# Attention scores over a behaviour sequence: order of the first loads, a copy shared by two engines, and two fewer filler matmuls

## The diff under test

Both halves of layer 1's weights are asked for sooner: on SyncE's queue behind the targets alone, ahead of the projection and the first quarter of the sequence; on ScalarE's queue first, ahead of the projection's rows for the positions and the positions. Quarter 0 is copied out of PSUM by two engines, its first pair by VectorE and its second by ScalarE, with a semaphore of its own, for which layer 1's first matmul and the second product wait. The fillers ahead of quarter 0's transposes are two in place of four.

```diff
+        s_half = sem("second_pair_copied_by_scalar")
...
             sp.dma_start(tgt_sb[:, :, :], tgt_v).then_inc(s_tgt, 16)
+            sp.dma_start(w1_sb[0:D, :, :], w1.rearrange("(n d) h -> d n h", d=D)).then_inc(s_w1, 16)
             sp.dma_start(proj_t2[:, :, :], proj_w[0:D, :].unsqueeze(1).to_broadcast([D, 2, D])).then_inc(s_proj, 16)
             load_first(sp, 0)
-            sp.dma_start(w1_sb[0:D, :, :], w1.rearrange("(n d) h -> d n h", d=D)).then_inc(s_w1, 16)
...
+            act.dma_start(w1_sb[D:2 * D, :, :], w1.rearrange("(n d) h -> d n h", d=D)).then_inc(s_w1, 16)
             act.dma_start(proj_p2[:, :, :], proj_w[D:D + POS, :].unsqueeze(1).to_broadcast([POS, 2, D]))\
                .then_inc(s_pos, 16)
             act.dma_start(pos_t[:, :], pos_emb.rearrange("s j -> j s")).then_inc(s_pos, 16)
-            act.dma_start(w1_sb[D:2 * D, :, :], w1.rearrange("(n d) h -> d n h", d=D)).then_inc(s_w1, 16)
...
+            act.wait_ge(s_lifted, 1)
+            nc.scalar.activation(quad_columns(0)[:, 1, :, :], lifted_columns(0)[:, 1, :, :], ACT.Copy).then_inc(s_half, 1)
             act.wait_ge(s_pset, U_MM)
...
                 if u == 0:
                     pe.wait_ge(s_x1, x1_count(0))
+                    pe.wait_ge(s_half, 1)
...
-            warm(4, pL2[2])
+            warm(2, pL2[2])
             lift_quad(0)
...
                 for p in (2 * u, 2 * u + 1):
+                    if p == 1:
+                        dve.wait_ge(s_half, 1)
...
             dve.wait_ge(s_lifted, 1)
-            nc.vector.tensor_copy(quad_columns(0), lifted_columns(0)).then_inc(s_x1, 1)
+            nc.vector.tensor_copy(quad_columns(0)[:, 0, :, :], lifted_columns(0)[:, 0, :, :]).then_inc(s_x1, 1)
```

## What the kernel has to compute

```python
B, S, D = (512, 200, 64); POS_DIM = 2; H1, H2 = (80, 40)
tgt = jnp.broadcast_to(target_emb[:, None, :], (B, S, D))
pos = jnp.broadcast_to(pos_emb[None, :, :], (B, S, POS_DIM))
tgt = jnp.concatenate([tgt, pos], axis=-1) @ proj_w + proj_b
din = jnp.concatenate([tgt, sequence_emb, tgt - sequence_emb, tgt * sequence_emb], axis=-1)
h = jax.nn.sigmoid(din @ w1 + b1)
h = jax.nn.sigmoid(h @ w2 + b2)
score = (h @ w3 + b3)[..., 0]
score = jnp.where(mask == 0, jnp.float32(NEG_INF), score)
attn = jax.nn.softmax(score, axis=-1)
return jnp.einsum('bs,bsd->bd', attn, sequence_emb)
```

## Where the time went without the edit

| | |
|---|---|
| time, median of 3 runs | 269.71 us (269.4 to 271.3) |
| the profiled execution's own time | 271.29 us |
| its span | 269.5 us |
| TensorE busy | 261.3 us (97%) |
| VectorE busy | 221.2 us (82%) |
| ScalarE busy | 160.3 us (59%) |
| GpSimd busy | 199.2 us (74%) |
| TensorE's share of the chain that ended last | 94% |
| read from HBM | 51.11 MB, mean 190 GB/s |

### Profiler output for the unedited kernel

How to read it: one execution, slowest core, us unless ns; L and a number is a source line. 1 busy time by engine, 2 the same in 40 slices (tenths; PEclk the granted TensorE clock), 3 DMA queues, 4 the chain that set the end, 5 groups by cost and what they waited for, 6 DMA issues and landing times.

```text
span 269.5 us, 5801 instructions
## 1 busy us (share of the span) xinstructions
PE 261.3 (97%) x2242; PEld 87.7 (33%) x2242; DVE 221.2 (82%) x314; ACT 160.3 (59%) x270; POOL 199.2 (74%) x138
## 2 busy tenths in 40 slices
PE   7999999999999999999999999999999999999883
PEld 5753223322322332323233223223323332332252
DVE  1568999699698896996996996988969969956694
ACT  2374665764774775586567647747655855677611
POOL 8410000099899899899898998998998998979470
PEclk9999999999999999999999999999999999999999
DMA  5989999999998998999989999999989999720401
GB/s 125 277 143 162 159 149 169 144 327 169 176 337 133 158 340 128 166 340 154 199 281 166 191 304 143 234 253 165 270 200 171 258 221 292 280 98 2 155 1 22
DMA packets 201427, 51.62 MB, mean 192 GB/s; under 512 B 192648, under 2 KB 195256, under 8 KB 201400
## 3 DMA queue, kind: packets, MB, share of 16 engines
q1 hardware_dynamic: 200336, 51.13, 85.8%
q10 hardware_dynamic: 680, 0.08, 0.2%
q0 software_dynamic: 384, 0.04, 0.1%
HBM read 51.11 MB, written 0.13 MB: 190 GB/s over the span
## 4 chain that ended last, share of the span: by engine, by line
PE 94%; DVE 2%; ACT 1%; issue 1%; POOL 0%; POOLq 0%; ACTq 0%
PE pA L499 34%; PE pB L511 17%; PE pL L528 16%; PE pL L535 10%; PE pB L549 8%; PE pL L556 2%; PE pL L577 1%; PE pA L414 1%; PE pL L437 1%; PE pL L414 1%; PE pT L425 1%; ACT G L354 1%; DVE mix_v L818 1%; PE pA L437 0%; PE pL L549 0%
## 5 line engine op out<-in xcount | busy, mean ns | idle before, releaser
L713 POOL TENSOR_TENSOR mix<-mix 128x520 f32<-128x520 f32 (+5 forms) x48 | 95.7, 1994 | 4.5
L345 ACT ACTIVATE HidA<-HidA,VA 128x512 f32<-128x512 f32 x100 | 67.0, 724 | 24.0 <-DVE HidA L871 24.0
L702 POOL TENSOR_TENSOR mix<-seq_sb,E 128x4096 f32<-128x4096 f32 (+2 forms) x12 | 76.2, 6351 | 4.9 <-ACT E L377 4.8
L354 ACT ACTIVATE G<-pL,bias 128x512 f32<-128x512 f32 x100 | 60.6, 688 | 28.8 <-PE pL L535 28.8
L742 DVE SCALAR_TENSOR_TENSOR X<-pT,P_pair,X 128x512 f32<-128x512 f32 x100 | 69.7, 738 | 1.3 <-ACT X L322 1.2
L871 DVE TENSOR_TENSOR HidA<-pA,UA 128x1024 f32<-128x1024 f32 x50 | 59.9, 1197 | 3.0 <-PE pA L499 2.6
L732 DVE STREAM_TRANSPOSE X<-squares 128x1024 f32<-128x1024 f32 x46 | 56.8, 1234 | 0.0
L499 PE MATMUL pA<-X,w_seq 64*64 64x512 f32 x400 | 53.3, 603 | 0.1
L499 PE MATMUL pA<-X,w_sb 64*64 64x512 f32 x400 | 51.9, 589 | 0.0
L511 PE MATMUL pB<-X,wB 128*32 128x512 f32 x400 | 48.1, 598 | 0.0
L528 PE MATMUL pL<-HidA,w2A 64*64 64x512 f32 x400 | 47.5, 590 | 0.0
(11 more groups left out here) (135 smaller groups left out, 146.0 us busy)
## 6 DMA issues: line engine op xcount, KB each, us to landing
squares<-in_L_rec_sequence_emb SPq DMA_DIRECT2D x92, 256.0 KB, 4.9
seq_sb<-in_L_rec_sequence_emb SPq DMA_DIRECT2D x11, 2048.0 KB, 9.7
seq_sb<-in_L_rec_sequence_emb SPq DMA_DIRECT2D x4, 512.0 KB, 7.5
seq_sb<-in_L_rec_sequence_emb SPq DMA_DIRECT2D x1, 1024.0 KB, 5.3
mask_i<-in_r_mask SPq DMA_DIRECT2D x1, 400.0 KB, 5.9
tgt_sb<-in_L_rec_target_emb SPq DMA_DIRECT2D x1, 128.0 KB, 2.3
out_dram<-result SPq DMA_DIRECT2D x1, 128.0 KB, 2.0
w_sb<-in_L_rec_w ACTq DMA_DIRECT2D x1, 80.0 KB, 5.4
```

The source lines that it names most:

```text
L345: last = nc.scalar.activation(h, h, ACT.Tanh, scale=0.5, bias=VA[:, 4 * u + i:4 * u + i + 1])
L354: nc.scalar.activation(G[p % NG][:, :], pL2[p % 4][:, :], ACT.Tanh, scale=0.5, bias=bias2[:, 0:1])\
L702: nc.gpsimd.tensor_tensor(mix[:, 0:k, 0:n, 0:D], seq_sb[c % RING][:, 0:k, 0:n, :], e[:, 0:k, 1:n + 1].unsqueeze(3).to_broadcast([P, k, n, ...
L713: nc.gpsimd.tensor_tensor(mix[:, 0:k, 0:n, :], mix[:, 0:k, 0:n, :], mix[:, 0:k, n:2 * n, :], ALU.add)\
```

## A guess before measuring

The prediction took TensorE to bound the kernel. Its terms, -0.55 us for fillers, -0.1 for the shared copy and +0.2 for late projection and positions, summed to -0.45 us, giving 269.3 us, range 268.5 to 270.9.

## On the chip

The edit cost 1.0% of the run time.

The changed kernel takes 272.97 us (median of 4 runs, 272.86 to 274.14), the kernel before 269.57 us (median of 4, 269.4 to 271.3); the profiled executions are among these runs. The medians are 3.4 us apart, and the measured ratio is 1.0105, with a 95% interval of 1.0066 to 1.0145. Against the median of these 38 runs, 271.51 us, the changed kernel is only 1.5 us slower: what its runs lack is the executions of 269 to 270 us.

The account below looks back on a forecast made before the run.

Parts of the forecast that it names:

- That TensorE bounds the kernel and the start counts in full: Whole kernel: TensorE busy 224.22 of 225 us in the long middle, so start savings or losses reach the end nearly whole.
- a little lateness there costs perhaps 0.2 us: Start, projection and positions now behind the weights in their queues: the projection's matmul slightly late, about +0.2 us.
- the rise to 2.4 GHz at 10.4 us: Start, within quarter 0's transposes: TensorE rises from 1.2 GHz at about 10.4 us, probably not earlier with fewer fillers.
- Two fillers fewer: Ahead of quarter 0's transposes: frees 1.00 us, but slower transposes leave a gain of about 0.55 us.
- That asking for the weights early gives the path nothing: Start: weights held VectorE until 8.02, but its quarter 0 copy began only at 11.29, behind the transposes; no gain.
- That the copy by two engines gives at most 0.1 us: Quarter 0's copy of 1.22 us: halving frees VectorE about 0.6 us sooner, gaining at most 0.1 us at layer 1.
- The way to slower that was named: Start: targets, projection and positions 1.6 us late, TensorE idle, clock rise later, giving 271.8 us; over 1% slower: 0.06.
- The price of the rise: Start, in the way to slower: TensorE's rise to 2.4 GHz coming 3 us later, worth 1.5 us.

## Review

### Why the prediction was wrong

The main cause of the loss is the new order on ScalarE's queue. The positions are asked for behind half of layer 1's weights and land at 7.42 us, and TensorE, which had finished the projection, stands idle for 1.25 us. With this order alone changed in the kernel before, four executions took 272.5 to 275.5 us; with it alone put back in the changed kernel the ratio to the kernel before was 1.0018 (0.9963 to 1.0074). An idle stretch made in another way is enough: with the old order and TensorE held back by a wait for the weights, idle for 1.79 us, six executions took 271.96 to 275.44 us. With the idle stretch of the changed kernel filled by six fillers, two of ten executions took 269.78 and 270.20 us, the positions being asked for as late. Where TensorE stood so idle (the changed kernel, the same with one copy, the queue's order alone, the made wait), none of 20 executions took 270.2 us or less; of the others (the kernel before, the queue put back, two fillers fewer, the idle stretch filled) 18 + 4 + 2 + 2 = 26 of 72 did.

The forecast was 269.3 us; the change took 272.97. Part of the 3.4 us between the medians is the draw of the four runs before, 269.57 us in the median where 38 more gave 271.51; the 272.97 us is outside the forecast's range either way. The size is read from two profiles that differ in this order alone and both had TensorE at 2.4 GHz by the positions' matmul: 269.80 us with the positions asked for first, 272.86 us as changed.

- The positions' matmul begins at 7.46 in place of 6.32 us: 1.14 us.
- By quarter 1's transposes the lag is 1.91 us (12.20 against 10.29), 0.77 more. Between them the granted clock is 0.50, and quarter 0's transposes take 1.71 us in the chain where 1.02 is their price at 2.4 GHz; the faster kernel gave back 0.45 us there, in which it waited for the weights.
- By quarter 3's transposes it is 3.55 us (22.36 against 18.81), 1.64 more: in layer 1's second step the granted clock is 0.55, and the 16 instructions of 1.88 us take 3.38 us.
- The spans differ by 3.2 us (271.1 against 267.9). The rest of the lag, 0.35 us, is made up further on.

This is the loss by one way, with TensorE at 2.4 GHz before the idle stretch and the clock falling behind it. Where TensorE was still at 1.2 GHz, the same order cost about as much: with it alone changed in the kernel before, an execution of 273.35 us had its positions' matmul 1.32 us and quarter 1's transposes 1.98 us later than one of the kernel before of 271.29 us, at a granted clock of 1.00 throughout the start, because the rise came later. That is 273.35 us with four fillers; less the 0.48 us that two fewer gave, it is 272.9 us by estimate. Of the changed kernel's four runs the two with a mean granted clock of 0.987 (272.86 and 272.99 us) fit the first way; the one of 0.999 (272.95 us) fits the second, though no profile shows it.

Point by point:

**That TensorE bounds the kernel and the start counts in full: right.** From 30 to 255 us it was busy 225.00 us after against 224.22 before, and of a lag of 3.55 us at 22 us 3.2 us reached the end.

**The step that failed: "a little lateness there costs perhaps 0.2 us", for the projection and the positions behind the weights.** It was the term that decided the outcome, and it had a row for the projection only: for the positions no row was given, and before the change TensorE was merely found busy until 6.9 us by a slow projection of 2.07 us. The lateness cost 1.14 us, and the clock behind it 0.77 and 1.64 us, together 3.55 in place of 0.2. The projection, on the other queue, cost little: in the changed kernel its matmul was still released by VectorE's copy of the targets, 0.2 us later than before, and with the positions' queue put back it waited 0.38 us for its load.

**A weakness beside it: the level of the clock was taken from one profile as if it were the kernel's.** The forecast placed the rise to 2.4 GHz at 10.4 us (with the 0.21 us that a transpose of quarter 0 took at a granted clock of 0.50, in place of the fillers' 0.25, it comes to 10.6). That profile was of an execution of 271.29 us, the slowest of the three; the median was 269.71. In the profile of 269.80 us, with the positions asked for first, the projection's two matmuls took 1.09 us, not 2.07: TensorE had risen by 5.3 us, and the projection hid less of the positions' wait. This did not decide the sign: with the queue's order alone changed, TensorE had the slow projection of 2.07 us and was still idle for 1.33 us. In "TensorE: Matmul & The Clock Gate", Part 1, the Trainium skill says that the throttled state is the default, that activity releases it, and that the moment differs from run to run of one kernel; the traces here agree as far as they go, with TensorE at 2.4 GHz by 5.3 us in one execution and only from 10.4 to 10.6 us in another, though these are of two kernels. No profile shows an execution of 269.4 to 269.7 us of the kernel before itself.

**Two fillers fewer: the mechanism was right where the rise is late.** 0.55 us was forecast; with the fillers alone taken out the transposes of quarter 1 began 0.48 us sooner and the span went from 269.5 to 269.0 us. Over ten executions it was no gain: ratio 1.0049 (1.0004 to 1.0094), with five of 272.18 to 272.64 us that no profile explains.

**That asking for the weights early gives the path nothing: right for the late rise only.** With an early one TensorE waited 0.45 us for the weights that VectorE had prepared, even with the early request on the other queue. The change takes that wait away, and it is far less than what the positions cost.

**That the copy by two engines gives at most 0.1 us: nothing contradicts it.** With it undone the changed kernel took 272.89 to 274.34 us, against 272.86 to 274.14 with it, which is too coarse to show 0.1 us.

**The way to slower that was named came near what happened.** It had targets, projection and positions 1.6 us late, TensorE idle, its rise 3 us later at a price of 1.5 us more, and 271.8 us, with a chance of 0.06 for over 1%. The positions alone were late. The price of the rise counts the idle time twice: of 3 us without the rise TensorE stands idle for 1.6, and half of the other 1.4 is 0.7 us. With the queue's order alone changed, quarter 0's transposes still took 1.71 us, up to 13.04 us, as at a granted clock of 0.50, so the rise was at least 2.4 us later than before, and that cost 0.66 us beyond the lateness of 1.32. That the granted clock can fall after it has risen, and again at 18.9 us, was not in the forecast.

What stays open: why the granted clock is low from 18.9 us, 11 us behind the idle stretch, with TensorE busy all the while. Many matmuls of 1 to 40 columns and a wait of 0.42 us lie ahead of it, but these are in the kernel of 269.80 us too, where the clock stayed at 1.00. Nor is the idle stretch the only way to a low clock: the kernel before had executions with a mean granted clock of 0.994 too, and one of ten executions with the positions asked for first had 0.987 (272.41 us); no profile shows one of these. The filled idle stretch was profiled in an execution with a late rise only.

### What to carry to other kernels

When a load moves ahead in a queue, look up when each load behind it lands and who waits for it, even if it is 1.6 KB of positions: the small one set the start here. In the start, around TensorE's rise to 2.4 GHz, an idle microsecond cost more than itself; here 1.14 us became 3.2, and 1.32 us 2.0 where the clock had not yet risen. Take the clock of a start from several executions, and compare the profiled one's own time with the median before its durations are used.

### What the runs showed of the hardware that was not expected

- One unchanged kernel has levels. Of its 38 executions beside the experiments, the kernel before took 269.3 to 270.2 us in 15 and 271.3 to 271.6 in 7. The profiles of the two levels (269.80 us with the queue put back, 271.29 us before) differ in when TensorE rises to 2.4 GHz.
- The profile shows a granted clock of 1.00 also where TensorE had not yet risen: the fillers before took 0.25 us each at a granted 1.00, and 0.13 is the time of quarter 1's transposes, of the same shape, at 2.4 GHz. Ahead of the first change only the durations tell the level.
- In the changed kernel the granted clock was 0.50 from 8.7 us on (0.88 over 7.5 to 8.7) although TensorE had been busy again since 7.46, and lay at 0.55 from 18.9 to 22.4 us in a stretch that was busy for 3.50 of 3.50 us.
- Asked for at 2.23 us behind the weights, the positions landed 5.20 us later; asked for at 1.34, ahead of them, they were there before 6.32. The Trainium skill says in "DMA: Bandwidth & Descriptors", "Queues, rings and completion order", that each DMA engine takes the descriptors of a ring in order; the later landing agrees, though 0.89 us of it is the later request.
